# A graph network on one core: the order of ScalarE's steps in a slot, and the first stage's fifth group

**Profiler page.** One profiled execution on the slowest core, in us unless ns is written; L12 is line 12 of the kernel. 1 busy time (PEld: TensorE's weight loads), 2 busy tenths in 40 slices (PEclk: granted clock), 3 DMA queues, 4 the chain that ended last, 5 costly groups with the idle time before them and its releaser, 6 DMA issues.

```text
span 1854.0 us, 27607 instructions
## 1 busy us (share of the span) xinstructions
PE 1679.3 (91%) x8353; PEld 1429.4 (77%) x8353; DVE 1303.8 (70%) x4974; ACT 1034.3 (56%) x2494; POOL 844.7 (46%) x1001
## 2 busy tenths in 40 slices
PE   4866899989999999999999999999999899999995
PEld 3755778878787887878777778777878788888884
DVE  2467477757678786765858887585767878666676
ACT  4676465665566556656655665575566563444431
POOL 1321254554464444444545434463454553644563
PEclk8576899999999999999999999999999999999998
DMA  5323111102011110101101121110101000000001
GB/s 196 98 96 99 41 41 41 35 7 73 9 41 52 35 52 29 49 33 41 41 26 38 41 69 35 41 41 21 55 7 47 29 30 23 12 7 12 12 2 45
DMA packets 60980, 78.85 MB, mean 43 GB/s; under 512 B 8712, under 2 KB 36640, under 8 KB 60832
## 3 DMA queue, kind: packets, MB, share of 16 engines
q1 hardware_dynamic: 60288, 76.54, 13.1%
q10 hardware_dynamic: 416, 0.52, 0.1%
q0 software_dynamic: 128, 0.02, 0.0%
HBM read 68.31 MB, written 8.75 MB: 42 GB/s over the span
## 4 chain that ended last, share of the span: by engine, by line
PE 60%; ACT 22%; DVE 11%; issue 5%; POOL 1%; DMA 1%; ACTq 0%; SPq 0%; POOLq 0%; DVEq 0%
PE bank L892 22%; ACT w L620 7%; PE bank L768 7%; PE bank L770 7%; PE bank L769 7%; PE bank L837 5%; PE bank L856 4%; ACT w L610 4%; PE bank L812 3%; PE bank L825 3%; DVE w L1054 2%; ACT L643 2%; ACT w L643 2%; DVE xs L1123 2%; PE bank L865 2%
## 5 line engine op out<-in xcount | busy, mean ns | idle before, releaser
L892 PE MATMUL bank<-w,gelu 128*128 128x256 f32 x3072 | 730.0, 381 | 1.4 <-DVE xs L1193 1.2
L892 PEld LDWEIGHTS bank<-w,gelu 128*128 128x128 f32 x3072 | 571.8, 190 | 80.1 <-DVE xs L1193 2.2
L660 ACT ACTIVATE gelu<-bank,bias 128x512 f32<-128x512 f32 x384 | 263.5, 687 | 636.4 <-PE bank L770 634.4
L768 PE MATMUL bank<-nT_hi,w_hi 128*128 128x512 f32 x768 | 375.4, 489 | 28.4 <-ACT gelu L660 20.5
L770 PE MATMUL bank<-nT_hi,w_lo 128*128 128x512 f32 x768 | 306.6, 399 | 0.0
L769 PE MATMUL bank<-nT_lo,w_hi 128*128 128x512 f32 x768 | 306.5, 399 | 0.0
L483 POOL TENSOR_TENSOR rstd_n<-vareps_n,half_neg 128x4 f32<-128x4 f32 x96 | 108.1, 1126 | 342.4 <-DVE vareps_n L1117 342.4
L1043 DVE TENSOR_TENSOR nT_lo<-bank,nT_hi 128x512 fp32r<-128x512 f32 x96 | 62.0, 686 | 262.4 <-ACT nT_hi L654 262.4
L507 POOL TENSOR_TENSOR xs<-xs,gamma 128x256 f32<-128x256 f32 x192 | 151.9, 791 | 199.8 <-PE bank L865 199.8
L1054 DVE CUSTOM_DVE_ANT_0 w<-w,edge 128x128 f32<-128x128 f32 x704 | 211.9, 356 | 17.1 <-DMA w<-head_terms 16.5
L620 ACT ACTIVATE w<-w,top,edged 128x128 f32<-128x128 f32 x512 | 203.2, 481 | 0.0
(11 more groups left out here) (106 smaller groups left out, 2358.1 us busy)
## 6 DMA issues: line engine op xcount, KB each, us to landing
w<-head_terms SPq DMA_DIRECT2D x128, 256.0 KB, 3.8
w<-unit_terms SPq DMA_DIRECT2D x48, 256.0 KB, 3.2
xin<-in_x_dram SPq DMA_DIRECT2D x16, 512.0 KB, 5.8
out_dram<-xs SPq DMA_DIRECT2D x16, 512.0 KB, 3.2
adj_in<-in_adj_dram SPq DMA_DIRECT2D x16, 256.0 KB, 5.9
w<-in_L_gnn_W_dram SPq DMA_DIRECT2D x3, 1024.0 KB, 7.5
unit_terms<-endsT SPq DMA_DIRECT2D x192, 0.5 KB
xs<-in_L_gnn_W_dram SPq DMA_DIRECT2D x4, 512.0 KB, 7.3
```

What stands on the lines that cost most here:

```text
L660: act.activation(gelu[:, e % RG, :], up_bank[f % 2][:, :], ACT.Gelu, bias=bias1[:, l * FT + f:l * FT + f + 1]).then_inc(s_g, 1)
L768: pe.matmul(dst, a_hi, b_hi, start=first, stop=False)
L892: mm = pe.matmul(half(down_bank[g], g), gelu[:, e % RG, c], w2[:, l, f, :], start=f == 0 and g % 2 == 0, stop=f == FT - 1 and g % 2 == 1)
```

**Old kernel.**

| | before |
|---|---|
| time, median of 3 runs | 1853.58 us (1851.58 to 1855.8) |
| profiled execution: time / span | 1855.85 us / 1854.0 us |
| busy: PE, DVE, ACT, POOL | 1679.3 (91%), 1303.8 (70%), 1034.3 (56%), 844.7 us (46%) |
| a matmul of `up`, L768 / L769 / L770, mean | 489 / 399 / 399 ns |
| a matmul of `down`, L892, mean | 381 ns |
| gelu of one tile, L660, mean | 687 ns |
| a head's leaky step, L610: each of 4 activations, mean | 391 ns |
| granted TensorE clock in 40 slices, tenths | `8576899999999999999999999999999999999998` |

**Task.**

```python
x1 = layernorm(x + relu(heads(x, adj)))      # 64 graphs of 128 nodes, 256 features
# heads: xp = x @ W_proj; for each of 8 heads (32 columns):
#   scores = leaky_relu(a_src[i] + a_dst[j] + b); masked by adj; softmax over j; att @ xh
y = x1
for l in range(3):                           # one attention head, mask adj + identity
    attn = softmax(masked(leaky_relu(y @ w_src + (y @ w_dst).T + b[l])))
    h = layernorm(y + attn @ y) * g1[l] + beta1[l]
    y = layernorm(h + gelu(h @ W1[l] + b1[l]) @ W2[l] + b2[l]) * g2[l] + beta2[l]
out = layernorm(x1 + y)
```

**Patch.** In an `xk` slot ScalarE's copies of x turned stand ahead of step 3's gelu and leaky steps, and the copies of the first two projections ahead of the gelu of steps 4 and 5. The leaky step of the head scored last in a slot moves from step 7, ahead of the third gelu of the next unit, to step 1 of the next slot. In the first stage group 4 is turned at the end of the step before the last and projected within the last step, as groups 1 to 3 are, through the banks of `up`; what stood behind the last step's loop is gone. In that last step ScalarE's leaky and exponential steps of unit 1 stand behind the heads' leaky steps, and VectorE does unit 1's maximum ahead of unit 0's normalization.

```diff
--- before.py
+++ after.py
@@ -188,10 +188,10 @@
 
 
         def x_bank(k, part):
-            return ([Z, V1] if k < TEAM else [V0, V1] if k == TEAM else [Z, T])[part]
+            return ([Z, V1] if k <= TEAM else [Z, T])[part]
 
         def project_bank(k, g):
-            return up_bank[g % 2] if k < TEAM else HB
+            return up_bank[g % 2] if k <= TEAM else HB
 
         agg_bank = [Z, Z, T, T]
 
@@ -413,8 +413,9 @@
                         load_w1(b)
                 if j >= FIRST + 2:
                     load_w2(j - FIRST - 2)
+                if j == FIRST + 2:
+                    load_x(TEAM)
                 if heads_of(j + 1, 0) is not None:
-                    load_x(heads_of(j + 1, 0))
                     load_adj(heads_of(j + 1, 0))
                 if heads_of(j, 0) is not None:
                     head_terms_out(heads_of(j, 0))
@@ -676,31 +677,25 @@
                     head_exp(k, q, 2 * q)
                     head_exp(k, q, 2 * q + 1)
                     headT(k, 2 * q)
-                    if q < 2 and xk < TEAM:
+                    if q < 2:
                         xh_part(xk, 2 * q)
                         xh_part(xk, 2 * q + 1)
-                    if q == 3 and xk + 1 < TEAM:
+                    if q == 3 and xk < TEAM:
                         xT_part(xk + 1, 0)
                         xT_part(xk + 1, 1)
-                    if q == 1 and later:
-                        leaky(*later)
-                    if q == 2:
-                        if after:
-                            for part in range(KD):
-                                nT_part(*after, part)
-                        if later:
-                            exponential(*later)
+                    if q == 2 and after:
+                        for part in range(KD):
+                            nT_part(*after, part)
                     if q + 1 < PAIRS:
                         head_leaky(k, 2 * q + 2)
                         head_leaky(k, 2 * q + 3)
                     elif k + 1 < TEAM:
                         head_leaky(k + 1, 0)
                         head_leaky(k + 1, 1)
-                if xk == TEAM:
-                    for part in range(2):
-                        xT_part(xk, part)
-                    for g in range(G):
-                        xh_part(xk, g)
+                    if q == 1 and later:
+                        leaky(*later)
+                    if q == 2 and later:
+                        exponential(*later)
                 if after:
                     act.wait_ge(s_bias, 1)
                     gelu_part(*after, 0)
@@ -716,22 +711,24 @@
                 for f in range(FT):
                     if done and f < len(done[2]):
                         headT(done[0], done[2][f])
+                    if xk is not None and f == 3:
+                        xT_part(xk, 0)
+                        xT_part(xk, 1)
+                    if xk is not None and f in (4, 5):
+                        xh_part(xk, f - 4)
                     if now and f < 5:
                         gelu_part(*now, f + 3)
                     if after and f == 5:
                         gelu_part(*after, 0)
-                    if f in (2, 3, 6) and scored(j, f) and f < 5:
+                    if f == 1 and scored(j - 1, 6):
+                        head_leaky(*scored(j - 1, 6))
+                    if f in (2, 3) and scored(j, f):
                         head_leaky(*scored(j, f))
                     if f == 3 and later:
                         leaky(*later)
                     if f == 4 and after:
                         for part in range(KD):
                             nT_part(*after, part)
-                    if xk is not None and f == 3:
-                        xT_part(xk, 0)
-                        xT_part(xk, 1)
-                    if xk is not None and f in (4, 5):
-                        xh_part(xk, f - 4)
                     if f == 5:
                         if later:
                             exponential(*later)
@@ -751,8 +748,6 @@
                             gelu_part(*after, 1)
                         if later:
                             probsT(*later)
-                        if scored(j, 6):
-                            head_leaky(*scored(j, 6))
                         if after:
                             gelu_part(*after, 2)
 
@@ -798,15 +793,13 @@
             def project(k, g, turned=0):
 
                 pe.wait_ge(s_xb_free, KD * k + g // 2 + 1)
-                if k < TEAM:
+                if k <= TEAM:
 
                     wait(pe, s_src, k * G + max(g - 1, 0))
                 else:
                     pe.wait_ge(s_src, k * G + g)
                     if g == 0:
                         pe.wait_ge(*hT_read(turned - 1))
-                        if turned == TEAM * H:
-                            pe.wait_ge(*hT_read(turned - 2))
                 c = slice(g * P, (g + 1) * P)
                 for d in range(KD):
                     mm = pe.matmul(project_bank(k, g)[:, 0:PW], xT[:, d, c], wp[:, d, :],
@@ -915,25 +908,21 @@
                         if q == 2:
                             turn_norm(*after)
                         if q == 3:
+                            pe.wait_ge(s_src, (TEAM + 1) * G)
                             up(*after, 0)
                             up(*after, 1)
-                    if xk < TEAM and q < 2:
+                    if q < 2:
                         project(xk, 2 * q)
-                    if xk + 1 < TEAM and q == 3:
+                    if xk < TEAM and q == 3:
                         turn_x(xk + 1, 0)
                         turn_x(xk + 1, 1)
                     turn_head(k, 2 * q + 1, 0)
                     head_sum(k, q, EARLY[q], 0)
-                    if xk < TEAM and q < 2:
+                    if q < 2:
                         project(xk, 2 * q + 1)
                     for b, f in pieces[4 * q:4 * q + 4]:
                         weights_bias(b, f)
                     head_sum(k, q, EARLY[q], 1)
-                if xk == TEAM:
-                    for part in range(2):
-                        turn_x(xk, part)
-                    for g in range(G):
-                        project(xk, g, TEAM * H)
                 if later:
                     if after:
                         pe.wait_ge(s_nT_lo, rank[after] * KD + KD)
@@ -1225,7 +1214,7 @@
                     return
                 for q in range(PAIRS):
                     headT(k, 2 * q + 1)
-                    if q == 1 and xk < TEAM:
+                    if q == 1:
                         head_terms_ready(xk)
                     if q + 2 < PAIRS:
                         pair(k, q + 2)
@@ -1238,10 +1227,10 @@
                     if q == 0 and after:
                         attention_sums(*after)
                     if q == 1:
+                        if later:
+                            max_and_shift(*later)
                         if after:
                             normalize("n1", rank[after], xs[:, after[0] % RS, :, :])
-                        if later:
-                            max_and_shift(*later)
                         if lk is not None:
                             heads_stats(lk)
                     if q == 2:
@@ -1261,8 +1250,6 @@
                             for g in range(G):
                                 src_dst(*latest, g)
                             turn_dst(*latest)
-                if xk == TEAM:
-                    head_terms_ready(xk)
 
             def slot(j):
                 before, now, after, later, latest = (unit(j + i) for i in range(-1, 4))
```

**Predicted.** TensorE, busy 91% of the span with its clock near the upper level from the fifth slice on, was taken as the bound. Terms of 19, 2, 9 and 6 us summed to 36 us, giving 1818 us, range 1806 to 1835.

**Outcome.** The kernel now needs 3.8% less time.

The changed kernel takes 1783.47 us (median of 4 runs, 1780.51 to 1785.87), against 1854.4 us for the kernel before beside it: a ratio of 0.9619, with a 95% interval of 0.96 to 0.9637. That is 71 us faster, twice the 36 us that were forecast, and outside the range.

A forecast was written before the change was run, and what follows sets the result against it.

The forecast's parts named there:

- The copies of x: xk slots, step 3: TensorE's wait for the copies of x turned goes, gelu finding its input no earlier; 19 us.
- the projections' copies: TensorE's wait for the projection's own copies, 5.5 us, part of it in the first stage; 2 us counted.
- The leaky step: Moved leaky step: waits up to 6.5 us for its maximum with a gelu queued behind; 6 us counted.
- The first stage: Group 4's turning and projections, 10.6 us, leave the chain; about 1 us remains before the next step; 9 us counted.
- The danger that was named: Copies wait for turning, delaying gelu over 2 us per xk slot; leaky step 1.6 us in 24 slots; about 1865 us.

**Why the prediction had the direction right and half the size.**

The prediction was 1818 us, 36 us faster, with a range of 1806 to 1835. The kernel became 71 us faster, to 1783.47 us.

**The main cause.** ScalarE works through its list in order, and short copies that TensorE needed at once stood behind leaky steps that nobody needed yet. The copies of x in the xk slots (the eleven slots in which a later group's x is turned and projected) are the largest part: with ScalarE's copies of x turned and of its projections alone put back, the changed kernel took 1820.5 us, 37 us more. The leaky step that held up a head's turned probabilities comes next: with it alone put back the kernel took 1808.5 us, 25 us more. The first stage's fifth group is the smallest: with the first stage of before the kernel took 1798.3 us, 14.8 us more. The three add up to 77 us where the whole change is 71. The kernel before was itself 1.4 us slower beside these three than beside the changed kernel; counted against it, the parts are 36, 24 and 13 us, 73 in all.

**The copies of x: mechanism right, term too small.** The prediction said that TensorE's wait for the copies of x turned goes away when they stand ahead of step 3's gelu and leaky steps, that the gelu loses nothing by it, and counted 19 us for it and 2 us for the projections' copies. The waits went: 1.86 and 0.32 us in each of eleven slots, 24 us. These slots became 37.0 us shorter in all. The terms that were missing are two. In six of the eleven slots of before the granted clock fell from its upper to its lower level (2.4 to 1.2 GHz) 0.5 to 1.3 us behind that wait, matmuls took 0.63 instead of 0.40 us for a while, and the slot was 41.3 us long where its neighbours of the same kind were 39.7; six times 1.6 us is nearly 10 us. And an idle time costs the overlap of the matmuls on its two sides as well, about 0.3 us a slot. The prediction had read the clock as near the upper level from the fifth slice on, since one digit for 46 us hides a fall of a few microseconds. It also reckoned 3.8 us for the gelu and the two leaky steps ahead of the copies; in a slot of before they took 2.9 us (395.81 to 398.73), as four activations of 0.39 us overlap and take 1.26 us together. The sum did not rest on that.

That the fall belongs to the wait is shown by the runs: with the wait of 1.9 us it came in 6 of 11 slots of the kernel before and in 4 of 11 with the copies put back; with no such wait it came in none of 11 in the changed kernel, nor in the ones with the leaky step put back ahead of its gelu or set behind it, the one with the first stage of before and the one with the projections' copies alone put back. With the wait cut to 0.7 us it came in none of 11 either. Which of the slots with a wait it takes was not found. The Trainium skill, in "TensorE: Matmul & The Clock Gate", section "What's actually happening", says that the clock is set by how busy TensorE has been of late; these traces agree, with 10 falls in 22 slots that waited 1.9 us and none in 55 that did not.

**The leaky step: right that it costs, wrong in what it held up.** The prediction said that the leaky step at the end of a slot waits up to 6.5 us for its maximum and holds up the gelu behind it, and counted 6 us out of TensorE's 20.5 us of waits for gelu. The wait of 6.5 us is not that step's: it stands 27.5 us into the run, in the first stage, and the five others, of 1.1 to 2.9 us, stand in the middle of slots. At the end of a slot the step only took its own 1.28 us. TensorE's waits for gelu stayed: 18.4 us in the changed kernel. Twelve of the 13 of before lie behind the head exponentials and ScalarE's table load of 1.28 us, which come ahead of the leaky step in the list, so that moving it could not touch them; the other lay in the first stage. In the kernel before, one of the twelve, a wait that ends with the gelu at 376.63 us, has the leaky step (L610) behind it:

```profile
375.34 1.28 ACT L660 ACT_TABLE_LOAD   x1
376.63 0.69 ACT L660 ACTIVATE gelu<-bank,bias 128x512 f32<-128x512 f32 x1
...
377.70 1.27 ACT L610 ACTIVATE w<-w,ends 128x128 f32<-128x128 f32 x4
```

What the leaky step did hold up is the instruction after that gelu: the copy (`hT`) of a head's turned probabilities, which opens the next slot and which the first head sum needs at once. Of TensorE's waits for that copy in the kernel before, 25.9 us in 24 times, none is left in the changed kernel; 24 is the number of slots that have such a leaky step. The failed step was to look at the leaky step's next successor only: the term was 6 us by way of gelu, and 25 us was measured by way of the copy. Putting the leaky step behind the gelu, where it holds up no gelu but still the copy, gave 1807.1 us, the same as putting it ahead of it.

**The first stage: the path right, the size somewhat too small.** The prediction counted 9 us, about 9.6 for turning and projecting the fifth group behind the loop, and took it that ScalarE's new order inside the step would make up for the copies it adds. Putting the old first stage back measured 14.8 us, or 13 against the kernel before of the same occasion. In the two profiles of before and after, the times up to the first matmul of the down projection differ by 11.2 us. The third `up` tile starts at 195.43 instead of 205.10 us, which is 9.7 us, and the last 1.6 us are clock again: from there to the first down matmul it takes 4.6 instead of 6.2 us. The third up tile of before shows matmuls of 0.63 us, and this one of 0.39 to 0.40:

```profile
206.05 0.63 PE L768 MATMUL bank<-nT_hi,w_hi 128*128 128x512 f32 x1
```

```profile
195.43 0.48 PE L763 MATMUL bank<-nT_hi,w_hi 128*128 128x512 f32 x1
...
195.99 0.40 PE L765 MATMUL bank<-nT_hi,w_lo 128*128 128x512 f32 x1
```

What the new order inside the step gave beyond the copies is within the scatter: the fifth head's exponentials begin at 173.5 to 176.6 us in the six profiled kernels with the new first stage, and at 175.9 and 176.5 us in the two with the old. The moves of this stage were put back together only, so what each of them is worth is not shown.

**The danger that was named.** The prediction's slower case was that ScalarE's copies, now first, would wait for TensorE's turning and so delay a gelu. They do wait, 1.21 us in one of these slots of the changed kernel, but the pair is done 0.76 us before the gelu's input is:

```profile
376.26 1.08 ACT L594 ACTIVATE xT<-bank 128x512 f32<-128x512 f32 x2 [1.21 <-PE bank L789]
378.10 0.69 ACT L661 ACTIVATE gelu<-bank,bias 128x512 f32<-128x512 f32 x1 [0.76 <-PE bank L765]
```

The other half of that case, the moved leaky step's 1.6 us in 24 slots, does not show either: the 24 slots among the first 35 that are not xk slots became 21.7 us shorter. Nor does the 1865 us come out of its terms: over 2 us in eleven slots and 1.6 us in 24 are 60 us, which would be 1878 us on top of the forecast and 1914 on top of the kernel before.

A little was given back elsewhere: the waits of TensorE for VectorE's low parts (`nT_lo`, the low half of a split operand) went from 7.9 to 11.0 us. In three slots TensorE now comes there 1.0 us sooner, while VectorE's chain ahead of the low parts takes as long as before (16.6 us in both traces, in the first of the three), so the wait of 2.2 us became one of 3.2. With the leaky step put back these waits were 7.9 us again. Two of the three slots became longer, by 0.4 and 1.1 us; the clock fell in both of them behind that wait, in the kernel before in one of the three.

**What to carry to other kernels.**

On an engine that works in order, put the short copies that the bounding engine needs next ahead of the long steps whose result is wanted only later, and when judging one step's place, follow the list beyond its next instruction to the first that the bounding engine waits for. Go through every line of the bounding engine's waits, with its count: a count that equals the number of slots of one kind points to the cause, as 24 did here. Where a wait recurs in every period, compare the lengths of the periods: two lengths with the same waits point to the clock, which a row of 40 digits cannot show.

**What the runs showed of the hardware that was not expected.**

An idle time of TensorE of 1.9 us within otherwise dense work was followed by a stretch at the lower granted clock in 10 of 22 slots, at 1.6 us each, so that such a wait cost about 0.7 us more on average than its length (10 x 1.6 / 22). Of 11 waits of 0.7 us none was. The length of the wait alone does not settle it: in the eight profiled kernels, between the first and the last `down` matmul, 2 of 72 waits of 1.0 to 1.2 us for `hT` were followed by such a fall, none of 86 waits of 1.5 us for gelu, and 18 of 24 waits of 2.2 to 3.2 us for `nT_lo` had a fall in them or behind them. All 30 falls of the clock in that part lay within a wait of over 1 us or up to 1.4 us behind its end; what decides between one wait and the next was not found. Besides, a wait cost more than its counted length at the full clock too: with a wait of 0.7 us ahead of a projection, the way from one dense step to the next was 0.96 us longer (3.40 against 2.44), and the whole slot 1.0 us.
